# Delta rule in chunks: 16x16 diagonal blocks inverted by forward substitution on GpSimd, joined by one pair of small products

## The diff under test

The 32 x 32 diagonal blocks are built another way. VectorE transposes the blocks into lanes, four partitions to a block (`lanes`). GpSimd inverts both 16 x 16 diagonal blocks of each by forward substitution, four columns of the inverse in each partition: 15 steps, each a product and a subtraction that wait for the one before (`solve`, cut into five pieces in the order). VectorE turns the result back (`columns`, `turned`), ScalarE spreads it with a mask over the halves (`spread`), one pair of small products (`y32`, `z32`) joins two 16 x 16 blocks to 32 x 32. The two rounds of squares, quads and octets go, with the mask product and the addition of the unit matrix on GpSimd. `y64` and all behind it stay. The order of all engines is written anew.

```diff
+HB, WAYS, STEPS = QB // 2, 4, 3
...
 ORDER = {
     "PE": """
...
+        O.ks.3 X.o_turn.1 O.qs.3 O.w.3 S.v_turn.0 O.s.3 O.pw.3 O.ks.4 S.v_turn.1 O.qs.4 S.k_turn.1 O.w.4 L.proj.1.0.0 O.s.4 O.pw.4 L.proj.1.0.1 O.ks.5
+        L.proj.1.1.0 O.w.5 O.qs.5 S.gate.0.0 O.s.5 S.y32 L.proj.1.1.1 O.ks.6 S.z32 O.pw.5 O.w.6 X.out.0 O.qs.6 O.s.6 O.pw.6 S.y64 O.ks.7 S.gate.0.1
+        O.w.7 S.z64 O.qs.7 O.pw.7 X.out.1 L.proj.2.0.0 S.y128 L.proj.2.0.1 L.proj.2.1.0 L.proj.2.1.1 S.z128 L.pair.0 S.w.0 L.pair.1 S.s.0 L.pair.2
+        S.ks.1 L.pair.3 S.pw.0 S.w.1 O.o_turn.0 S.qs.1 S.s.1 S.pw.1 X.out.2 S.ks.2 S.qs.2 X.out.3 E.proj.0.0.0 S.w.2 E.proj.0.0.1 E.proj.0.1.0
+        E.proj.0.1.1 S.s.2 L.k_turn.0 S.gate.1.0 S.gate.1.1 S.pw.2""",
...
     "POOL": """
-        X.wo X.stats S.blocks S.one L.split X.og.0 S.qg X.og.1 L.scalars""",
+        X.wo S.solve.0 S.solve.1 S.solve.2 S.solve.3 S.solve.4 X.og.0 L.split X.og.1 L.scalars O.stats L.qg""",
...
-    ad, above, below = sb("ad", [P, TB, QB]), sb("above", [P, 2, TB, QB]), sb("below", [P, 2, TB, QB])
...
-    tp, ttp, ym = (two(n, [P, TB, QB]) for n in ("tp", "ttp", "ym"))
-    sq = sb("sq", [P, 2, TB, QB])
+    ad, lane = sb("ad", [P, TB, QB]), sb("lane", [P, QB, QB])
+    inv, term, first_term = (sb(n, [P, HB // WAYS, 2, HB]) for n in ("inv", "term", "first_term"))
+    cols, yh = sb("cols", [P, TB, HB]), sb("yh", [P, TB, HB])
...
-        def blocks(n):
...
-            inc(nc.gpsimd.tensor_tensor(above[:], ad[:].unsqueeze(1).to_broadcast(both), minus[:].unsqueeze(2).to_broadcast(both), ALU.mult), "above")
-
-        def plus_one(n):
...
+        def solve(n, j):
...
+            if j == 0:
+                W("lane", n, 1)
+                if n >= 1:
+                    W("cols", n - 1, 1)
+            for i in range(STEPS * j, STEPS * (j + 1)):
+                known, rows = i // WAYS + 1, HB - 1 - i
+                below = lane[:, i + 1:i + 2, i:i + 1]
+                below = bass.AP(below.tensor, below.offset, [[QB * QB, P], [0, known], [HB * QB + HB, 2], [QB, rows]])
+                source, product = (unit, first_term) if i == 0 else (inv, term)
+                if i >= 1:
+                    W("solved", n, 2 * i)
+                inc(nc.gpsimd.tensor_tensor(product[:, 0:known, :, i + 1:], below,
+                                            source[:, 0:known, :, i:i + 1].to_broadcast([P, known, 2, rows]), ALU.mult), "solved")
+                W("solved", n, 2 * i + 1)
+                if i == 0:
+                    inc(nc.gpsimd.tensor_tensor(inv[:], unit[:], first_term[:], ALU.subtract), "solved")
+                else:
+                    rest = inv[:, 0:known, :, i + 1:]
+                    inc(nc.gpsimd.tensor_tensor(rest, rest, term[:, 0:known, :, i + 1:], ALU.subtract), "solved")
...
-                    last = nc.tensor.matmul(one_of(n, r)[:, c, :], lhs(c, r), rhs[r, c, :], start=True, stop=True)
+                    last = nc.tensor.matmul(one_of(n, r)[:, c, 0:HB], lhs[r, c, :], rhs[r, c, 0:HB], start=True, stop=True)
             return last
 
-        def squares(n, i):
...
-        def quads(n, i):
...
-        def octets(n, i):
...
+        def y32(n):
...
+            W("spread", n, 2)
+            inc(packed(n, ad, tp[n % 2]), "y32")
+
+        def z32(n):
+            W("ttp", n, 1)
+            W("yh", n, 1)
+            inc(packed(n, ttp[n % 2], yh), "z32")
...
+        def spread(n):
...
+            W("cols", n, 1)
+            for i in range(2):
+                inc(nc.scalar.activation(tp[n % 2][:, :, i * HB:(i + 1) * HB], cols[:], ACT.Copy, scale=half[:, i:i + 1]), "spread")
+
+        def y32(n):
+            W("y32", n, 1)
...
+            inc(nc.scalar.activation(yh[:], one_of(n)[:, :, 0:HB], ACT.Copy, scale=half[:, 2:3]), "yh")
...
+        def lanes(n):
+            W("ad", n, NQ)
             if n >= 1:
...
+                W("solved", n - 1, 2 * HB - 2)
+            spread = bass.AP(ad[:].tensor, ad[:].offset, [[TB * QB, P], [1, QB], [QB, TB], [0, WAYS]])
+            inc(nc.vector.transpose(lane[:].rearrange("p t (c w) -> p t c w", w=WAYS), spread), "lane")
+
+        def columns(n):
+            W("solved", n, 2 * HB - 2)
...
+            inc(nc.vector.transpose(cols[:].rearrange("p c (k w) -> p k c w", w=WAYS), inv[:].rearrange("p k b r -> p k (b r)")), "cols")
+
+        def turned(n):
+            W("spread", n, 2)
+            inc(nc.vector.transpose(flat(ttp[n % 2][:]), flat(tp[n % 2][:])), "ttp")
+
+        def whole(n):
+            W("z32", n, 1)
+            left = tp[n % 2][:, :, 0:HB]
+            inc(nc.vector.tensor_tensor(left, left, one_of(n)[:, :, 0:HB], ALU.add), "tp")
+            W("tp", n, 1)
+            inc(nc.vector.transpose(flat(ttp[n % 2][:]), flat(tp[n % 2][:])), "ttp")
```

More of the change, by code:

```diff
@@ L744 @@
 QB = 32
-SMALL = 8
+HB, WAYS, STEPS = QB // 2, 4, 3
 S_BETA, S_NGEX, S_BGC, S_GC = range(4)
@@ L760, in delta_inputs @@
     rows, cols = np.arange(P)[:, None], np.arange(P)[None, :]
-    r, c = np.arange(P)[:, None] % QB, np.arange(QB)[None, :]
-    small = r // SMALL == c // SMALL
-    minus = [-(small & (c > r)).astype(np.float32), -(~small & (c > r)).astype(np.float32)]
+    half = np.arange(P) % QB // HB
+    column = WAYS * np.arange(HB // WAYS)[None, :] + np.arange(P)[:, None] % WAYS
+    unit = np.broadcast_to((column[:, :, None, None] == np.arange(HB)).astype(np.float32), (P, HB // WAYS, 2, HB))
     return {
@@ L768, in delta_inputs @@
         "c_below": (rows > cols).astype(np.float32),
-        "c_minus": np.stack(minus, 1),
-        "c_eye": (r == c).astype(np.float32),
+        "c_half": np.stack([half == 0, half == 1, -1.0 * half], 1).astype(np.float32),
+        "c_unit": unit,
     }
@@ L1244 @@
     "PE": """
[L1245 to L1249, removed]
@@ L1250 @@
-        S.w.4 S.qs.4 L.sq.1 S.s.4""",
+        O.ks.3 X.o_turn.1 O.qs.3 O.w.3 S.v_turn.0 O.s.3 O.pw.3 O.ks.4 S.v_turn.1 O.qs.4 S.k_turn.1 O.w.4 L.proj.1.0.0 O.s.4 O.pw.4 L.proj.1.0.1 O.ks.5
+        L.proj.1.1.0 O.w.5 O.qs.5 S.gate.0.0 O.s.5 S.y32 L.proj.1.1.1 O.ks.6 S.z32 O.pw.5 O.w.6 X.out.0 O.qs.6 O.s.6 O.pw.6 S.y64 O.ks.7 S.gate.0.1
+        O.w.7 S.z64 O.qs.7 O.pw.7 X.out.1 L.proj.2.0.0 S.y128 L.proj.2.0.1 L.proj.2.1.0 L.proj.2.1.1 S.z128 L.pair.0 S.w.0 L.pair.1 S.s.0 L.pair.2
+        S.ks.1 L.pair.3 S.pw.0 S.w.1 O.o_turn.0 S.qs.1 S.s.1 S.pw.1 X.out.2 S.ks.2 S.qs.2 X.out.3 E.proj.0.0.0 S.w.2 E.proj.0.0.1 E.proj.0.1.0
@@ L1251 @@
+        E.proj.0.1.1 S.s.2 L.k_turn.0 S.gate.1.0 S.gate.1.1 S.pw.2""",
     "ACT": """
-        O.z64 O.v_turn.1 X.pw.6 X.w.7 O.y128 S.silu.0 X.pw.7 O.z128 S.silu.1 S.tap.2.0 O.w.0 S.tap.2.1 O.pw.0 O.w.1 S.blocks O.gate.0 O.pw.1 O.w.2
-         S.sq.0 X.norm.0 X.norm.1 O.pw.2 L.tap.0.0 O.w.3 L.tap.0.1 S.silu.2 O.pw.3  O.w.4 S.sq.1 X.o_turn.0 O.gate.1 S.v_turn.0
-        O.pw.4 O.w.5 X.o_turn.1 X.og.0 O.pw.5 S.diag L.tap.1.0 O.w.6 S.y64 L.tap.1.1 X.og.1""",
+        X.norm.0 O.pw.0 O.w.1 X.o_turn.0 O.pw.1 S.blocks X.norm.1 O.w.2 L.tap.0.0 L.tap.0.1 S.silu.2 O.pw.2 O.gate.1 O.w.3 X.o_turn.1 O.pw.3
@@ L1255 @@
+        S.v_turn.0 S.v_turn.1 O.w.4 L.tap.1.0 O.pw.4 O.w.5 S.spread X.og.0 X.og.1 S.y32 L.tap.1.1 O.pw.5 O.w.6 S.diag S.y64 O.pw.6 O.w.7 S.gate.0
+        S.z64 O.pw.7 L.silu.0 L.silu.1 S.y128 L.tap.2.0 L.tap.2.1 S.z128 S.w.0""",
     "DVE": """
-        X.o_turn.0  S.oc.1 O.s.5 O.ks.6 X.o_turn.1 O.pw.2 S.k_turn.0 O.pw.3 O.pw.4 O.s.6 L.conv.1.0 O.ks.7 O.pw.5 L.conv.1.1 L.conv.1.2
-        S.k_turn.1 O.pw.6 X.out.0 O.pw.7 L.decay S.s.0 L.pair.0 L.pair.1 S.ks.1 O.stats L.pair.2 L.pair.3 L.conv.2.0 S.s.1 L.conv.2.1 S.ks.2 L.first
@@ L1258 @@
-        L.conv.2.2  X.out.1 S.s.2 L.sq.0 S.pw.0  S.pw.1 S.ks.3 X.out.2 L.qd.0  X.out.3 S.s.3 E.conv.0.0 S.ks.4 L.oc.0
-         E.conv.0.1 S.s.4 L.sq.1 E.conv.0.2 S.ks.5  L.qd.1""",
+        O.s.3 L.conv.0.2 O.ks.4 X.o_turn.0 O.s.4 S.columns O.pw.2 O.ks.5 X.o_turn.1 S.turned O.s.5 S.k_turn.1 O.ks.6 O.pw.3 S.whole L.conv.1.0 O.s.6
+        X.out.0 O.ks.7 L.conv.1.1 O.pw.4 L.conv.1.2 O.pw.5 O.pw.6 O.pw.7 X.out.1 O.stats L.decay L.conv.2.0 L.pair.0 S.s.0 L.pair.1 L.pair.2 S.ks.1
+        L.pair.3 L.conv.2.1 S.s.1 L.conv.2.2 S.ks.2 L.lanes S.pw.0 S.pw.1 X.out.2 X.out.3 S.s.2 L.k_turn.0 E.conv.0.0 S.ks.3 E.conv.0.1""",
@@ L1290, in delta_heads @@
         t[1] = sb(name + "1", shapes[name])
-    minus, eye = sb("minus", [P, 2, QB]), sb("eye", [P, QB])
+    half, unit = sb("half", [P, 3]), sb("unit", [P, HB // WAYS, 2, HB])
     ln, ln2 = sb("ln", [P, 2]), sb("ln2", [P, 2])
@@ L1296, in delta_heads @@
     ss = two("ss", [P, NS, TB])
-    ad, above, below = sb("ad", [P, TB, QB]), sb("above", [P, 2, TB, QB]), sb("below", [P, 2, TB, QB])
-    tp, ttp, ym = (two(n, [P, TB, QB]) for n in ("tp", "ttp", "ym"))
-    sq = sb("sq", [P, 2, TB, QB])
+    ad, lane = sb("ad", [P, TB, QB]), sb("lane", [P, QB, QB])
+    inv, term, first_term = (sb(n, [P, HB // WAYS, 2, HB]) for n in ("inv", "term", "first_term"))
+    cols, yh = sb("cols", [P, TB, HB]), sb("yh", [P, TB, HB])
```

(91 more changed lines are left out.)

## The program it belongs to

```python
def step(S, inp):
    qt, kt, vt, at, bt = inp
    err = jnp.einsum('bhvk,bhk->bhv', S, kt) - vt
    S = at[..., None, None] * S - bt[..., None, None] * err[..., None] * kt[:, :, None, :]
    o = jnp.einsum('bhvk,bhk->bhv', S, qt)
    return (S, o)
...
q = _silu(_dwconv_causal(x @ Wq, conv_q_w, conv_q_b))   # k and v likewise
...
o = _gated_delta(q, k, v, alpha, beta, scale)
```

## Baseline

| what | value |
|---|---|
| time, median of three runs | 1997.33 us |
| span of the profiled execution | 1995.6 us |
| TensorE (PE) busy | 1895.3 us, 95% |
| VectorE (DVE) busy | 1608.0 us, 81% |
| ScalarE (ACT) busy | 1291.3 us, 65% |
| GpSimd (POOL) busy | 721.8 us, 36% |
| share of TensorE in the chain that ended last | 54% |
| the 32 mask products on GpSimd (L1475), first and last start | 656.3 us, 1840.8 us |

### Profiler output for the unedited kernel

The page is one execution under the profiler, slowest core; times in us unless marked ns, Lnnn a source line. Parts: engine busy times, 40 slices in busy tenths (PEclk is TensorE's granted clock), DMA queues, the critical chain, the costliest instruction groups (busy, mean ns, idle before and its releaser), DMA issues.

```text
span 1995.6 us, 65016 instructions
## 1 busy us (share of the span) xinstructions
PE 1895.3 (95%) x27558; PEld 1444.9 (72%) x27558; DVE 1608.0 (81%) x2753; ACT 1291.3 (65%) x2818; POOL 721.8 (36%) x993
## 2 busy tenths in 40 slices
PE   8899999998998899999999999999999999999887
PEld 4633333334788678888888888888888888888766
DVE  6699998982755678988988988888888888888566
ACT  2078888885433457667666766766766676676563
POOL 1234444453323223433433432432433433333233
PEclk9889999999999899999999999999999999999989
DMA  5201212111001111111111111111111011010101
GB/s 177 77 18 32 57 42 58 45 21 30 1 1 42 34 34 48 34 37 43 39 37 37 45 37 37 45 36 37 37 44 37 24 52 42 24 37 26 47 1 42
DMA packets 74190, 79.58 MB, mean 40 GB/s; under 512 B 13296, under 2 KB 60784, under 8 KB 73904
## 3 DMA queue, kind: packets, MB, share of 16 engines
q1 hardware_dynamic: 73904, 75.44, 12.7%
HBM read 66.11 MB, written 8.91 MB: 38 GB/s over the span
## 4 chain that ended last, share of the span: by engine, by line
PE 54%; DVE 7%; ACT 3%; POOL 2%; issue 2%; POOLq 0%; DVEq 0%
PE ps L1525 15%; PE ps L1555 6%; PE ps L1576 4%; PE ps L1601 3%; PE ps L1643 3%; PE ps L1667 3%; PE ps L1661 2%; PE ps L1691 2%; PE ps L1650 2%; POOL d_above L1475 2%; ACT d_ad L1743 2%; PE ps L1673 2%; DVE d_o_g L1912 2%; PE ps L1569 2%; PE ps L1679 1%
## 5 line engine op out<-in xcount | busy, mean ns | idle before, releaser
L1836 DVE SCALAR_TENSOR_TENSOR d_acc<-ps,d_par,d_acc 128x1023 f32<-128x1023 f32 (+2 forms) x288 | 364.1, 1264 | 13.6 <-ACT d_acc L1714 11.6
L601 ACT ACTIVATE a_prob<-ps 128x512 f32<-128x512 f32 (+2 forms) x640 | 309.6, 563 | 98.4 <-PE ps L567 93.2
L623 DVE TENSOR_REDUCE a_mx<-ps 128x2 f32<-128x1024 f32 (+2 forms) x320 | 336.6, 1113 | 34.5 <-PE ps L551 27.2
L1525 PE MATMUL ps<-x1p,d_wh 128*128 128x512 f32 x1024 | 351.2, 424 | 1.6 <-DVE d_acc L1836 1.6
L1714 ACT ACTIVATE d_acc<-ps,d_par 128x512 f32<-128x512 f32 x192 | 149.3, 778 | 130.6 <-PE ps L1525 129.1
L1457 POOL TENSOR_TENSOR d_og_l<-d_o_g,d_og_h 128x512 fp32r<-128x512 f32 x64 | 82.2, 1284 | 345.2 <-ACT d_og_h L1814 345.2
L1525 PE MATMUL ps<-x1p,d_wl 128*128 128x512 f32 x512 | 202.6, 396 | 0.0
L1525 PEld LDWEIGHTS ps<-x1p,d_wh 128*128 128x128 f32 x1024 | 173.3, 191 | 23.6 <-DVE d_acc L1836 2.3
L567 PE MATMUL ps<-q,k 51*128 51x512 bf16 (+2 forms) x640 | 175.6, 365 | 2.2 <-ACT a_prob L601 0.9
L510 POOL TENSOR_SCALAR_AFFINE_SELECT a_prob<-a_prob 128x128 f32<-128x128 f32 (+1 forms) x384 | 125.9, 332 | 124.0 <-ACT a_prob L601 113.4
L581 PE MATMUL ps<-a_prob,a_v 128*32 128x512 f32 (+3 forms) x1536 | 165.0, 502 | 0.4 <-POOL a_prob L510 0.2
(11 more groups left out here) (247 smaller groups left out, 4661.2 us busy)
## 6 DMA issues: line engine op xcount, KB each, us to landing
d_abc<-scratch_alpha SPq DMA_DIRECT2D x32, 512.0 KB, 3.9
d_gb<-scratch_g SPq DMA_DIRECT2D x32, 512.0 KB, 3.8
d_wr<-in_dw SPq DMA_DIRECT2D x16, 512.0 KB, 4.8
scratch_q<-p_parts SPq DMA_DIRECT2D x24, 128.0 KB, 2.4
q<-scratch_q SPq DMA_DIRECT2D x32, 96.0 KB
scratch_y<-a_oT SPq DMA_DIRECT2D x64, 36.0 KB
x_tok<-in_x SPq DMA_DIRECT2D x4, 512.0 KB, 7.2
q<-scratch_q SPq DMA_DIRECT2D x32, 64.0 KB
```

The lines of the kernel that those rows point to most:

```text
L601: inc(nc.scalar.activation(prob[:, y % PB, g:g + heads, off:], ps[:, PLACE["st", n, x], 0:heads * w].rearrange("p (h c) -> p h c", c=w), A ...
L623: inc(nc.vector.tensor_reduce(out, ps[:, bank:bank + 2, 0:heads * w].rearrange("p r (h c) -> p r h c", c=w), AX.X, ALU.max, negate=True), ...
L1525: last = nc.tensor.matmul(ps[:, bank, :], wp[g][:, k, i, :], x(part), start=(k == 0 and j == 0), stop=(k == KE - 1 and j == 2))
L1836: inc(nc.vector.scalar_tensor_tensor(acc[i][:, d:T], taps[:, 0:T - d], par[p][:, 4 * i + j:4 * i + j + 1], acc[i][:, d:T], ALU.mult, ALU.a ...
```

## On the chip

Run time went down by 3.4%.

The changed kernel takes 1927.66 us (median of four runs, 1926.36 to 1932.82) against 1996.55 us of the kernel before (median of four runs): a ratio of 0.966, interval 0.9646 to 0.9674, 69 us faster. The forecast was 1879 us; the range held the time by 2 us, and 69 of the 118 us forecast came.

The account below looks back on a forecast made before the run. The prediction took TensorE's work to set the time of a head unit: 1997 us, less 140 (about 4.4 us a unit over 32 units), plus 22 of waits, gives 1879 us, range 1845 to 1930.

Parts of the forecast that it names:

- small products (squares, quads, octets): On TensorE, per head unit: two squares and two octets at 0.68 us and two quads at 1.02 removed, 4.8 us in all.
- 1.2 us of joins: Added on TensorE per unit: two products of half the columns, at most 0.6 us each.
- allowance for new waits: VectorE at about 32 us, close to TensorE's floor, gives some gain back as waits: 0.7 us a unit, 22 us.
- saving at changes of shape: On TensorE, the 128-row product behind a small-product group takes 0.42 us instead of 0.22; four groups fewer save 0.8 us.
- 0.4 us of idle time a unit: In the kernel before, TensorE idles about 0.4 us of each 38.2 us head unit.
- the substitution hidden: GpSimd's 30 dependent operations, 9.5 us a unit, fit as latency between one stage's pair products and the next stage's joins.
- rival of GpSimd operations at 0.9 us each: Strided, broadcast operations make GpSimd need 40 us a unit and set the pace, 2050 us; chance of slower 0.08.
- VectorE at 32 us of a unit near 33.6: VectorE loses some 5.0 us, gains about 3.0, and stays at about 32 us a unit against TensorE's floor near 33.6.

## Looking back

### Why the forecast had the right side and too large a gain

**The main cause of the gain is work taken off TensorE.** The forecast took 4.8 us a unit of small products (squares, quads, octets) off TensorE and put 1.2 us of joins back on. Measured from start to start, the small products had taken 4.92 us, and the two joins take 1.33. When products of the old sizes were put back on TensorE in the changed kernel, and nothing else was altered, it took 2083.89 us instead of 1927.66. So neither VectorE's lighter load nor the new order made the gain: with them, but without TensorE's relief, the kernel ends 87 us above the kernel before, and the two joins, about 43 us, do not account for that.

**The step that failed is the allowance for new waits, 0.7 us a unit.** The forecast set it against 0.8 us saved at four fewer changes of shape (between 128-row products and groups of small ones), so that all the other products would cost about the same, net 3.7 us a unit. Measured, all the other products rose from 33.28 to 34.13 us a unit, 0.85 us more, and the pace went from 38.21 to 35.59 us over the whole stage: 2.6 us a unit. The time still fell inside the forecast's range, by 2 us, through its width and not because these waits were foreseen.

**The saving at changes of shape came.** The forecast read 0.2 us a group. In the timeline of TensorE in the kernel after, the first product here stands right ahead of a group of small products, the second right behind one, the third next to none:

```profile
1347.66 0.38 PE L1655 MATMUL ps<-d_w_sb,d_ktok 128*128 128x128 f32 x2
1347.97 0.73 PE L1581 MATMUL ps<-d_tp,d_ad 32*32 32x16 f32 x64
...
1350.40 0.49 PE L1661 MATMUL ps<-d_w_sb,d_ap 128*128 128x128 f32 x2
1350.72 0.39 PE L1649 MATMUL ps<-d_r_sb,d_tt 128*128 128x128 f32 x2
...
1351.87 0.39 PE L1655 MATMUL ps<-d_w_sb,d_ktok 128*128 128x128 f32 x2
1352.10 0.39 PE L1661 MATMUL ps<-d_w_sb,d_ap 128*128 128x128 f32 x2
```

From its start to the next start each takes 0.31, 0.32 and 0.23 us. So a group costs its two neighbours about 0.1 us each, and four fewer groups save about 0.8 us a unit. The waits then grew by about 0.85 + 0.8 = 1.65 us a unit, an estimate from these rows, where the forecast had 0.7. It fits with the six groups put back: at 0.2 us each they should have cost the other products 1.2 us, and these rose by 0.11, as the groups covered about 1.1 us of waits.

The largest waits of TensorE in a unit of the kernel after are for the state, for the end of the substitution, and for a convolution on VectorE:

```profile
1341.05 0.39 PE L1661 MATMUL ps<-d_w_sb,d_ap 128*128 128x128 f32 x2
1341.65 0.49 PE L1631 MATMUL ps<-d_state,d_kq 128*128 128x128 f32 x2 [0.21 <-DVE d_state L1894]
...
1345.94 0.40 PE L1530 MATMUL ps<-x1p,d_wl 128*128 128x512 f32 x1
1346.42 0.49 PE L1649 MATMUL ps<-d_r_sb,d_tt 128*128 128x128 f32 x2
...
1356.18 0.28 PE L1679 MATMUL ps<-d_wo_h,d_og_l 128*128 128x256 f32 x1
1356.54 0.73 PE L1530 MATMUL ps<-x1p,d_wh 128*128 128x512 f32 x2
```

The starts are 0.60, 0.48 and 0.36 us apart, where the same products elsewhere in the unit add 0.23, 0.23 and 0.12: waits of about 0.37, 0.25 and 0.24 us. The profile shows only 0.21 us of them as idle, as a busy record covers the rest. The forecast's 0.4 us of idle time a unit in the kernel before, read from the busy share, is a lower bound for the same reason. The other, smaller pieces of the 1.65 us were not followed up.

The first two of these waits are two paths of almost equal length. One is a closed loop through GpSimd: last pair product, lane transpose, 10.6 us of substitution, transpose back, a product of the recurrence, and so on to the next pair, 35.46 us around. The other is TensorE's own list with the recurrence's round over VectorE, where it waits for the state. Cutting seven substitution steps left the pace at 35.30 us a unit, leaving out the state's update left it at 35.36, both together (with VectorE's transpose back one step later) gave 34.62 and 1894.72 us. Either path hides the other, so each experiment alone seemed to clear it of blame. Leaving out the update lightens VectorE too, so how much of the 0.8 us is the wait itself stays open. Even then the other products of the changed kernel cost 33.31 us against 33.28 before the change. With 0.8 us saved at changes of shape, that leaves about 0.8 us more of waits than before the change, among them the one for the convolution, which is in that run's chain too.

**The forecast called the substitution hidden because it fitted into the time between two stages.** Its length was near: 9.5 us forecast, 10.6 measured with the hand-overs. But there was no slack: VectorE's list puts the transpose back ahead of the recurrence's next step, so TensorE waits for the substitution there. Moving that one step gave 1919.8 us. The rival of GpSimd operations at 0.9 us each did not come, as most took 0.22 to 0.30 us (its 14.9 us of GpSimd work a unit before is 15.1 by 78.91 of 200 us).

**VectorE was not full, but its order held TensorE up.** The forecast took 0.7 us of waits because it put VectorE at 32 us of a unit near 33.6. It was busy 166.2 of 200 us (178.4 before), 29.5 us of a unit of 35.46. The waits came from where its operations stand in the order: in the loop above, 8.6 of the 35.46 us pass on VectorE's side (0.8 behind the substitution, 3.0 in the middle of TensorE's stretch, 4.8 from the last pair product to the end of the lane transpose). With the substitution cut short the chain still spends 3.3 us a unit there, for two convolution steps and the state.

**The wind-down was not in the forecast.** From the last unit's mark (its lane transpose, before the change its mask product) to the end the kernel takes 165.6 us instead of 154.8, and that returns 10.8 us of the gain. There no other unit fills the rounds of the recurrence; in the changed kernel without the state's update it took 156.6 us, though what that would save in the kernel before was not measured. TensorE's granted clock lies lower in it. The columns are busy us by engine, then the clock; first the kernel before:

```profile
1880.00:1900.00 20.00, 14.10 (x89) 11.19 (x87) 11.44 (x38) 12.60 (x28) 6.08 (x8) 0.95 0.03 8
1900.00:1920.00 20.00, 16.70 (x76) 12.94 (x76) 13.73 (x36) 12.23 (x22) 7.58 (x8) 0.79 0.00 1
```

and the kernel after:

```profile
1800.00:1820.00 20.00, 11.77 (x54) 9.18 (x54) 7.09 (x26) 9.41 (x19) 4.73 (x6) 0.77 0.02 5
1820.00:1840.00 20.00, 13.74 (x58) 12.00 (x58) 10.66 (x30) 7.33 (x14) 5.01 (x6) 0.63 0.00 1
```

After the change TensorE is busy 11.8 of 20 us, and the clock falls to 0.63 in the next 20; before, it was busy 14.1, and the clock fell to 0.79. In the steady stretch of either kernel it is 1.00. Which part of the 10.8 us is the clock and which the order was not separated.

Put together, the forecast had 118 us, 32 units of 3.7. Measured in the two profiled executions: 31 intervals of 2.6 us make 81, less 10.8 in the wind-down, 70.5. Of the 48 us missing some 34 are the pace, 10.8 the longer wind-down, 3.7 the 32nd unit.

### What to carry to other kernels

Price the removal of work on a full engine twice: once as work, and once as filler, since the removed products also covered the waits of chains that run beside them. A new chain that is short enough to fit in a stage can still close a loop through the order of two engines; add up the loop once around and compare it with the new pace. When one cut moves next to nothing, cut the next-longest wait together with it before the first is called hidden.

### What the runs showed of the hardware

GpSimd's small strided operations cost what the rows of the kernel before suggested: 0.24 us for 24 elements and 0.46 for 128, with 0.07 us between dependent ones. The exception is one that runs beside a VectorE operation on two tensors in SBUF. A GpSimd addition over 8 elements (`d_ve`), 0.21 us before, takes 2.04 us beside VectorE's scan, in the timelines of the kernel after, VectorE first:

```profile
1358.14 2.27 DVE L1843 TENSOR_TENSOR_SCAN d_dec<-d_abc,d_dec 128x1032 f32<-128x1032 f32 x1
```

```profile
1358.36 2.04 POOL L1490 TENSOR_TENSOR d_ve<-d_mv,d_eps 128x8 f32<-128x8 f32 x1 [0.37 <-DVE d_mv L1905]
```

Both end at 1360.4 us: the one that started later ends with the other. It happens inside the substitution too: in the chain of the kernel after the subtraction at 1343.03 us takes 0.72 us beside VectorE's gating product (1342.96 to 1343.64), where its neighbours take 0.25, which lengthens the loop by nearly 0.5 us. It goes the other way as well. In the kernel before, the gating product on VectorE took 1.75 us in the mean and up to 2.82, as here behind a GpSimd product that started first:

```profile
1364.42 2.81 DVE L1912 SCALAR_TENSOR_TENSOR d_o_g<-d_gate,d_o_g 128x512 f32<-128x512 f32 x1
```

```profile
1364.30 2.37 POOL L1463 TENSOR_TENSOR d_kq<-d_kq,d_gb 128x1024 f32<-128x1024 f32 x1
```

After, in the new order, none of the 64 is held up:

```profile
L1911 DVE SCALAR_TENSOR_TENSOR d_o_g<-d_gate,d_o_g x64: 677/682/689, 740.4 to 1829.7; 128x512 f32<-128x512 f32 x64
```

That is 64 x 1.07 = 68 us less of VectorE, which the forecast did not have. It did not set the time: with products of the old sizes put back on TensorE, the kernel had the same relief of VectorE and took 2083.89 us. The Trainium skill, "SBUF — State Buffer", section "SBUF: two separate sides", says that a VectorE operation with two inputs in SBUF and a GpSimd operation that reads SBUF use one shared pair of ports, which the one that starts first holds for its whole instruction. The timelines agree, with 2.04 us for work of 0.21.
